# Two cross attentions in one Trainium2 kernel: score matmuls that name only the filled rows, and no clearing of the stacks

## The chip, the core and the metric

One core of a Trainium2 chip runs the whole program. The metric is device microseconds of one execution, here the median of three. The core has TensorE for matmuls (PE in the profile; its weight loads stand apart as PEld), VectorE (DVE), ScalarE (ACT), GpSimd (POOL) and the queue of SyncE (SP), which issues the transfers of the DMA engines. Each engine works through its own list of instructions in order; they wait for each other on semaphores.

## What is computed

The reference is a stack of four layers, each a cross attention and a feed-forward part, on x of 8 batches x 256 tokens x 128 channels with a context of the same shape. The change touches the attention of the third layer (8 heads of 16 channels, called L2 here) and of the fourth (16 heads of 8 channels, called L3). The fourth, cut to its core:

```
qh = (q @ Wq.T + bq).reshape(B, Qlen, N_HEADS, HEAD_DIM).transpose(0, 2, 1, 3)
kh = (k @ Wk.T + bk).reshape(B, Klen, N_HEADS, HEAD_DIM).transpose(0, 2, 1, 3)
vh = ...
score = jnp.einsum('bhqd,bhkd->bhqk', qh, kh) / np.sqrt(HEAD_DIM).astype(np.float32)
score = jnp.where(kv_mask[:, None, None, :], score, jnp.float32(-10000.0))
attn = jax.nn.softmax(score, axis=-1)
out = jnp.einsum('bhqk,bhkd->bhqd', attn, vh)
return out.transpose(0, 2, 1, 3).reshape(B, Qlen, D_MODEL) @ Wo.T + bo
```

The third has no mask and the same form.

## The kernel before

`stage_cross_attention` builds both attentions. A score is a float32 product of 16 or 8 channels. The kernel writes each float32 as three bf16 parts and lets one bf16 matmul sum the six products of parts that matter: it stacks the parts along the contraction. A stack has R = 6 x D rows (D channels per head: 96 rows for L2, 48 for L3) and then some extra rows: three rows in which the negated maxima of the scores stand on the query's side and ones on the key's side, so that the second score matmul gives the score less its maximum, and for L3 three more that carry the mask. `ROWS` is 99 for L2 and 54 for L3.

A stage has two blocks, with a barrier of all engines between them (and another stage, `norm_and_transpose`, before them).

The first block prepares. TensorE projects queries, keys and values (L1523, L1524, L1527), four batches a turn, two turns. VectorE first prepares the mask in L3 (L1485: cast of the mask bytes, 128x2048; L1487 to L1492: five operations of 8x256 on the mask rows, which a transfer brings), adds the output bias to the stream (L1495), and then adds the biases of the projections (L1499, L1501 or L1503, L1506) and computes the parts' rests (L1511, L1514). ScalarE rounds to the parts (L1475, L1478). The queue of SP writes constant rows of the stack to memory (L1437, L1438), then the parts (24 transfers, L1448), then for L3 the mask's rows (L1453), waits for all these and for the clears (`sp.wait_ge(rows_clear, 1)`, L1456), and loads the first three batches' stacks into the buffers `qs` and `ks` (three each, L1419). GpSimd clears these six buffers (L1463), for L2 the partitions from 96 on, for L3 all 128, and then sets the columns of ones and zeros in the three value buffers `val` (L1467, L1468). The clears are there because the score matmuls read all 128 partitions of `qs` and `ks`, of which the loads fill 99 or 54.

The second block loops over the eight batches, three stages deep: in the same slot TensorE scores batch b (L1644, 128 queries x 256 keys, two per head), scores batch b-1 again the other way round with the maxima (L1654, two per head) and multiplies its exponentials with the values (L1630, groups of four heads, each in 32 columns of the array, float32), and projects the output of batch b-2 in four output steps (L1680 twice, L1684, L1688, at heads 1, 5, 9 and 13 of L3). VectorE takes the maxima (L1583) and splits them in parts (L1556 to L1562); TensorE turns these (L1669, twice a batch); they travel through memory to the rows R to R+2 of `qs` (L1709, L1711). ScalarE takes the exponentials (L1614). Score banks and exponential banks are double. The order on each engine is written out by hand in `tensor_slot`, `vector_slot` and `scalar_slot`, head by head. L1669 is 24 columns wide for L2 and 128 for L3. The other transposes and output matmuls of both stages use all 128 rows and columns of the array.

Of the kernel before, what the change touches and what calls it, by code (L numbers as in the profile page):

```python
# [16 lines left out]
P = 128  # L17
B, L = 8, 256
# [34 lines left out]
class Kit:  # L53
# [37 lines left out]
    def sem(self, name):  # L91
        found = self.nc.alloc_semaphore(name=name)
        self.sems.append(found)
        return found
# [1283 lines left out]
def stage_cross_attention(k, tag, H, stream, norm, masked):  # L1378
# [12 lines left out]
    nc, w = k.nc, k.w  # L1391
    D, S = P // H, 4
    R, HL, HB, G = 6 * D, H * L, H // 2, H // 4
    ROWS = R + (6 if masked else 3)
    SLOTS = (0, 0, 0, 1, 1, 2), (0, 1, 2, 0, 1, 0)
    LATE = 1 if H > 8 else 0
    PAD = 96 if ROWS > 96 else 0
    SCALE = float(D) ** -0.5
    stack = nc.dram_tensor(f"{tag}_stack", [B, 2, ROWS * HL], BF16).ap()
    maxima = nc.dram_tensor(f"{tag}_maxima", [B, 2, 6 * HB * P], BF16).ap()  # L1400
# [1 line left out]
    RING = 3  # L1402
    NP = 8
    BS, BE, BV, B_MAX, B_OUT = (2, 3), (5, 6), (7, 0), 1, 4
    STEP = H // 4
    tt, ts, cp = nc.vector.tensor_tensor, nc.vector.tensor_scalar, nc.vector.tensor_copy
    with ExitStack() as local:
# [3 lines left out]
        sem = lambda n: k.sem(f"{tag}_" + n)  # L1411
        each = lambda n, c: [sem(f"{n}{j}") for j in range(c)]

        stacked, rows_clear = each("stacked", RING), sem("rows_cleared")

        def load(sp, b):

# [4 lines left out]
        with ExitStack() as early:  # L1422
# [11 lines left out]
            with nc.Block() as block:  # L1434
                @block.sync
                def _(sp):
                    sp.dma_start(stack[:, 0, R * HL:ROWS * HL].rearrange("b (r c) -> b r c", c=HL), k.d["stack_fill"][0:1, 0:ROWS - R, 0:HL].to_broadcast([B, ROWS - R, HL])).then_inc(fill, 16)  # L1437
                    sp.dma_start(stack[:, 1, R * HL:(R + 3) * HL].rearrange("b (r c) -> b r c", c=HL), k.d["stack_fill"][1:2, 0:3, 0:HL].to_broadcast([B, 3, HL])).then_inc(fill, 16)  # L1438
                    if masked:
                        sp.dma_start(mrow[:], k.d["mask_rows"]).then_inc(fill, 16)  # L1440
                    with sp.Fori(0, B // S) as i:
                        turn = bass.ds(i * S, S)
                        for n in range(3):
                            sp.wait_ge(part_r[n], (i + 1) * S)
                            for side, of_slot in enumerate(SLOTS):
                                for j in range(6):
                                    if of_slot[j] == n:
                                        sp.dma_start(stack[turn, side, j * P * L:(j + 1) * P * L].rearrange("b (p t) -> p b t", t=L),  # L1448
                                                     parts[:, turn, n, side * L:(side + 1) * L]).then_inc(wrote, 16)
                    if masked:  # L1450
                        sp.wait_ge(const_r, 1)
                        for j in range(3):
                            sp.dma_start(stack[:, 1, (R + 3 + j) * HL:(R + 4 + j) * HL].rearrange("b (h t) -> b h t", h=H), mpart[:, j, :].unsqueeze(1).to_broadcast([B, H, L])).then_inc(fill, 16)  # L1453
                    sp.wait_ge(fill, 16 * (6 if masked else 2))
                    sp.wait_ge(wrote, B // S * 16 * 12)
                    sp.wait_ge(rows_clear, 1)  # L1456
                    for b in range(RING):
                        load(sp, b)

                @block.gpsimd  # L1460
                def _(pool):
                    for x in qs + ks:
                        ins = nc.gpsimd.memset(x[PAD:P, :], 0.0)  # L1463
                    ins.then_inc(rows_clear, 1)
                    for n, x in enumerate(val):
                        pool.wait_ge(rows_clear, n + 1)
                        nc.gpsimd.memset(x[:, :, :, 0:1], 1.0)  # L1467
                        nc.gpsimd.memset(x[:, :, :, 1:32], 0.0).then_inc(rows_clear, 1)  # L1468

                @block.scalar  # L1470
                def _(act):
                    with act.Fori(0, B // S) as i:
                        for s in range(S):
                            act.wait_ge(qk_r, i * S + s + 1)
                            nc.scalar.copy(part(i * S + s, 0), qk[s][:]).then_inc(part_r[0], 1)  # L1475
                        for s in range(S):
                            act.wait_ge(rest_r, i * S + s + 1)
                            nc.scalar.copy(part(i * S + s, 1), rest[s][:]).then_inc(part_r[1], 1)  # L1478

                @block.vector  # L1480
                def _(v):
                    order = Order(k, v, "dve")
                    v.sem_inc(v_r, S)
                    if masked:
                        order.mark(cp(mask[:], w["mask_bytes"][:]))  # L1485
                        v.wait_ge(fill, 48)
                        order.mark(cp(mfloat[:], mrow[:]))  # L1487
                        order.settle()
                        order.mark(ts(mfloat[:], mfloat[:], -1.0, 1.0, ALU.mult, ALU.add))
                        order.settle()  # L1490
                        for j, c in enumerate(bf16_parts(-1e4 * np.sqrt(np.float32(D)))):
                            ins = ts(mpart[:, j, :], mfloat[:], c, None, ALU.mult)  # L1492
                        ins.then_inc(const_r, 1)
                    order.close()
                    tt(stream[:], stream[:], w[f"{tag}_bo"][:].unsqueeze(1).to_broadcast([P, NT, P]), ALU.add)  # L1495
                    with v.Fori(0, B // S) as i:
                        for s in range(S):
                            v.wait_ge(qk_ps, i * S + s + 1)
                            ts(qk[s][:, 0:L], k.bank[s][:, 0:L], w[f"{tag}_bq"][:, 0:1], None, ALU.add)  # L1499
                            if masked:  # L1500
                                nc.vector.scalar_tensor_tensor(qk[s][:, L:2 * L], k.bank[s][:, L:2 * L], w[f"{tag}_bk"][:, 0:1], mask[:, bass.ds((i * S + s) * L, L)], ALU.add, ALU.mult).then_inc(qk_r, 1)  # L1501
                            else:
                                ts(qk[s][:, L:2 * L], k.bank[s][:, L:2 * L], w[f"{tag}_bk"][:, 0:1], None, ALU.add).then_inc(qk_r, 1)  # L1503
                        for s in range(S):
                            v.wait_ge(v_ps, i * S + s + 1)
                            ins = tt(all_v[:, bass.ds((i * S + s) * T2, T2), :], k.bank[4 + s][:, 0:L].rearrange("p (t d) -> p t d", t=T2),  # L1506
                                     w[f"{tag}_bv"][:].unsqueeze(1).to_broadcast([P, T2, P]), ALU.add)
                            ins.then_inc(v_r, 1)
                        for s in range(S):
                            v.wait_ge(part_r[0], i * S + s + 1)  # L1510
                            tt(rest[s][:], qk[s][:], part(i * S + s, 0), ALU.subtract).then_inc(rest_r, 1)  # L1511
                        for s in range(S):
                            v.wait_ge(part_r[1], i * S + s + 1)
                            tt(part(i * S + s, 2), rest[s][:], part(i * S + s, 1), ALU.subtract).then_inc(part_r[2], 1)  # L1514

                @block.tensor
                def _(pe):
                    pe.wait_ge(ctx_in, 16)
                    for i in range(B // S):
                        for s in range(S):  # L1520
                            b = i * S + s
                            pe.wait_ge(v_r, b + 1)
                            nc.tensor.matmul(k.bank[s][:, 0:L], w[f"{tag}_wq"][:], flat(xnT[:, b * T2:(b + 1) * T2, :]), start=True, stop=True)  # L1523
                            nc.tensor.matmul(k.bank[s][:, L:2 * L], w[f"{tag}_wk"][:], ctxT[:, b, :], start=True, stop=True).then_inc(qk_ps, 1)  # L1524
                        for s in range(S):
                            for j in range(T2):
                                ins = nc.tensor.matmul(k.bank[4 + s][:, j * P:(j + 1) * P], ctxT[:, i * S + s, j * P:(j + 1) * P], w[f"{tag}_wv"][:], start=True, stop=True)  # L1527
                            ins.then_inc(v_ps, 1)
# [104 lines left out]
        def tensor_slot(pe, i, s, e, out):  # L1633
            mm = nc.tensor.matmul
            for h in range(H):
                if e is not None and h == LATE:
                    turn_maxima(pe, number(i, e), e, 1)
                if s is not None:
# [2 lines left out]
                        pe.wait_ge(stacked[s % RING], (i + s // RING) * 32 + 32)  # L1641
                    have(pe, mx_r, b * H + h + 1 - len(BS))
                    for j in range(2):
                        ins = mm(k.bank[BS[h % 2]][:, j * L:(j + 1) * L], q[:, h * L + j * P:h * L + (j + 1) * P], kk[:, h * L:(h + 1) * L], start=True, stop=True)  # L1644
                    ins.then_inc(s_ps, 1)
                    if h == HB + 1:
                        turn_maxima(pe, b, s, 0)
                if e is not None:
# [2 lines left out]
                        pe.wait_ge(nrow[h // HB][e % RING], (i + e // RING) * 16 + 16)  # L1651
                    have(pe, ex_r, b * H + h + 1 - len(BE))
                    for j in range(2):
                        ins = mm(k.bank[BE[h % 2]][:, j * L:(j + 1) * L], kk[:, h * L + j * P:h * L + (j + 1) * P], q[:, h * L:(h + 1) * L], start=True, stop=True)  # L1654
                    ins.then_inc(e_ps, 1)
                    if h == 0:
                        pe.wait_ge(val_r, b + 1)
# [247 lines left out]
```

## Time and profile before

| | us |
|---|---|
| median of 3 runs | 1612.17 |
| lowest and highest | 1611.86, 1614.38 |
| profiled execution, its span | 1610.7 |
| L2: preparation | 863.0 to 901.0 |
| L2: loop | 901.0 to 992.0 |
| L3: normalising and transposing | 1074.6 to 1085.2 |
| L3: preparation | 1085.2 to 1145.1 |
| L3: loop | 1145.1 to 1301.9 |

Over the whole span TensorE is busy 79%, VectorE 50%, ScalarE 44%, GpSimd 19%. Since a barrier stands between the blocks, such a share is a mean over parts with different limits; each stretch has to be read by itself, with the table that gives busy times by stretch, and then the timelines of the engines in it. In a timeline a row is one instruction or several alike in a row (x3), with their first start and the time to the end of the last; in brackets stands how long the engine was idle before and what released it. A row of queue SP (SPq) tells when transfers were issued, not when they landed. The granted clock of TensorE (PEclk) is 1.00 at 2.4 GHz and 0.50 at 1.2 GHz.

### The profile page before, as it was taken

Reading aid. Unit: us, or ns where it says so; the run is one execution under the profiler, and the core shown is the slowest. Engines: PE = TensorE matmul, PEld = TensorE weight load, DVE = VectorE, ACT = ScalarE, POOL = GpSimd, SP = SyncE. Lnnn points to the kernel's source line nnn. Section 1 sums busy time; section 2 is a strip of 40 time slices with the busy share of each in tenths; the row PEclk is TensorE's granted clock in tenths of the full one; section 3 lists DMA queues with packets and bytes.
Section 4 is the critical chain, followed back from the end, with each engine's and each line's share of the span. In section 5 each row is a group of like instructions: output and inputs, shape, how many; then the busy total and the mean of one; then the engine's idle time right before and its main releaser. Section 6 shows DMA issues by size and latency. Waiting matters only on the chain. (4 is left out here: it accounts for less than half of the span.)

```text
span 1610.7 us, 26502 instructions
## 1 busy us (share of the span) xinstructions
PE 1271.3 (79%) x7998; PEld 960.1 (60%) x8002; DVE 799.0 (50%) x3017; ACT 709.2 (44%) x1602; POOL 308.1 (19%) x570
## 2 busy tenths in 40 slices
PE   4744499999999997999974575742488848999998
PEld 3532266666666666999963243532144437998997
DVE  3465665553755537112138685369577657111111
ACT  1326467576675753433422352312155634444432
POOL 1110025154251543000005001635000050000000
PEclk9875699999999997999997697966599968999999
DMA  4240000000000000000033420013411000000000
GB/s 129 68 169 0 7 7 1 4 4 0 7 0 0 0 0 1 1 0 0 0 130 110 161 84 2 0 37 111 123 49 47 25 0 1 1 0 0 0 0 26
DMA packets 49027, 52.64 MB, mean 33 GB/s; under 512 B 6786, under 2 KB 43788, under 8 KB 47564
## 3 DMA queue, kind: packets, MB, share of 16 engines
q1 hardware_dynamic: 48956, 51.85, 10.1%
q8 instruction: 26, 0.43, 0.1%
q14 instruction: 45, 0.37, 0.1%
HBM read 37.71 MB, written 14.91 MB: 33 GB/s over the span
## 5 line engine op out<-in xcount | busy, mean ns | idle before, releaser
L1083 DVE SCALAR_TENSOR_TENSOR x_stream<-bank,e_gate_now,x_stream 128x128 f32 x288 | 81.1, 344 | 357.4 <-PE bank L1129 338.0
L1111 ACT ACTIVATE e_h<-bank,w_L_b 128x512 f32<-128x512 f32 x160 | 106.4, 689 | 152.2 <-PE bank L1161 152.2
L1614 ACT ACTIVATE L_prob<-bank 128x512 f32<-128x512 f32 x192 | 112.6, 602 | 117.2 <-PE bank L1654 115.8
L1129 PE MATMUL bank<-w_L_W,e_h 128*128 128x128 f32 x1280 | 155.3, 280 | 4.8 <-DVE x_stream L1083 2.8
L1129 PEld LDWEIGHTS bank<-w_L_W,e_h 128*128 128x128 f32 x1280 | 152.1, 195 | 9.5 <-DVE x_stream L1083 3.2
L1583 DVE TENSOR_REDUCE L_nmax<-bank 128x2 f32<-128x512 f32 x192 | 123.2, 683 | 27.2 <-PE bank L1644 26.0
L810 DVE CUSTOM_DVE_ANT_0 ca_sm<-bank,ca_bar 128x128 f32<-128x128 f32 (+1 forms) x256 | 81.1, 353 | 109.6 <-ACT ca_prob L853 105.4
L1111 ACT ACTIVATE e_h<-bank 128x512 f32<-128x512 f32 x128 | 76.4, 599 | 114.1 <-PE bank L1161 108.0
L1644 PE MATMUL bank<-L_ks,L_qs 128*128 128x256 bf16 x384 | 81.5, 299 | 53.2 <-DMA L_ks<-L_stack 43.8
L1159 PE MATMUL bank<-e_x_high,e_first_high 128*128 x288 | 119.8, 416 | 1.0 <-DVEq L1060 1.0
L1129 PEld LDWEIGHTS bank<-down_w,e_h 128*128 128x128 f32 x1024 | 118.6, 192 | 2.2
L1129 PE MATMUL bank<-down_w,e_h 128*128 128x128 f32 x1024 | 118.8, 275 | 0.0
L1160 PE MATMUL bank<-e_x_low,e_first_high 128*128 x288 | 113.9, 395 | 0.0
L1161 PE MATMUL bank<-e_x_high,e_first_low 128*128 x288 | 113.7, 395 | 0.0
L860 ACT COPY ca_pT<-bank 128x384 f32<-128x384 f32 x128 | 61.3, 479 | 65.4 <-PE bank L904 64.9
L1644 PEld LDWEIGHTS bank<-L_ks,L_qs 128*128 128x128 bf16 x384 | 31.5, 102 | 84.7 <-DMA L_ks<-L_stack 44.2
L916 PE MATMUL bank<-ca_pT,ca_v 128*64 128x256 f32 x256 | 79.9, 404 | 0.0
L1654 PE MATMUL bank<-L_qs,L_ks 128*128 128x256 bf16 x384 | 74.6, 281 | 5.1 <-DMA L_qs<-L_maxima 2.5
L897 PE MATMUL bank<-ca_k,ca_q 128*128 128x256 f32 x256 | 76.5, 380 | 0.0
L917 PE MATMUL bank<-ca_pT,ca_v 128*64 128x256 f32 x256 | 73.8, 379 | 0.0
L84 POOL TENSOR_TENSOR tick<-eps 1x1 f32<-1x1 f32 x128 | 24.1, 188 | 253.8 <-DVE ca_rden L773 252.1
L765 POOL TENSOR_SCALAR ca_prob<-ca_prob,ca_rden,ca_zc 128x256 f32<-128x256 f32 x128 | 70.2, 549 | 0.0
(339 smaller groups left out, 2498.8 us busy)
## 6 DMA issues: line engine op xcount, KB each, us to landing
L_stack<-L_parts SPq DMA_DIRECT2D x48, 256.0 KB, 3.0
w_L_W<-in_L_W SPq DMA_DIRECT2D x2, 2560.0 KB, 12.6
L_qs<-L_stack SPq DMA_DIRECT2D x8, 432.0 KB
L_ks<-L_stack SPq DMA_DIRECT2D x8, 432.0 KB
L_qs<-L_stack SPq DMA_DIRECT2D x8, 396.0 KB
L_ks<-L_stack SPq DMA_DIRECT2D x8, 396.0 KB
up_w<-in_L_up_w SPq DMA_DIRECT2D x1, 2048.0 KB, 8.1
down_w<-in_L_down_w SPq DMA_DIRECT2D x1, 2048.0 KB, 12.5
```

The costliest lines, as they stand in the source:

```text
L810: ins = nc.vector.tensor_tensor_reduce(out=sm[m][:, a:b], in0=k.bank[2 + g % NS][:, a:b], in1=bar[s][:, a:b], scale=1.0, scalar=2 * NEG, o ...
L897: mm(bank[:, P:3 * P], q[s][:, h, P:2 * P], kk[s][:, h // 2, :], start=True, stop=True).then_inc(s_ps, 1)
L916: mm(o, val[s][:, 0, h * D:(h + 1) * D], r[:, P:3 * P], start=True, stop=False)
L1083: ins = nc.vector.scalar_tensor_tensor(xt, k.bank[DOWNS[e % ND]][:, t * P:(t + 1) * P], gate_now[:, t, e:e + 1], xt, ALU.mult, ALU.add)
L1111: nc.scalar.activation(h[e % 2][:, c, :], k.bank[UPS[u % NU]][:], act_fn, bias=w["L3_b1"][:, u:u + 1] if bias else 0.0).then_inc(act_r, 1)
L1129: ins = nc.tensor.matmul(o, h[e % 2][:, c, t * P:(t + 1) * P], second[:, e, c * P:(c + 1) * P], start=(c == 0), stop=(c == 3 and not gated))
L1159: nc.tensor.matmul(hidden, high, turn(x_high), start=True, stop=False)
L1160: nc.tensor.matmul(hidden, high, turn(x_low), start=False, stop=False)
L1161: nc.tensor.matmul(hidden, low, turn(x_high), start=False, stop=True).then_inc(up_ps, 1)
L1583: nc.vector.tensor_reduce(nmax[s % RING][:, 2 * h:2 * h + 2], k.bank[BS[h % 2]][:].rearrange("p (t l) -> p t l", t=2), AX.X, ALU.max, nega ...
L1614: nc.scalar.activation(flat(prob[h % NP][:]), k.bank[BE[h % 2]][:], ACT.Exp, scale=SCALE).then_inc(ex_r, 1)
L1644: ins = mm(k.bank[BS[h % 2]][:, j * L:(j + 1) * L], q[:, h * L + j * P:h * L + (j + 1) * P], kk[:, h * L:(h + 1) * L], start=True, stop=True)
```

## The change

The score matmuls name the rows 0 to `ROWS` of the buffers in place of all 128, so the partitions behind them are never read. The six clears go, and with them the semaphore of the clears, the wait on it ahead of the loads, and the waits between the value buffers' own clears. Nothing else changes: the loads filled only these rows before, too, and the value buffers are set as before.

```diff
-    PAD = 96 if ROWS > 96 else 0
...
-        stacked, rows_clear = each("stacked", RING), sem("rows_cleared")
+        stacked = each("stacked", RING)
...
-                    sp.wait_ge(rows_clear, 1)
...
-                    for x in qs + ks:
-                        ins = nc.gpsimd.memset(x[PAD:P, :], 0.0)
-                    ins.then_inc(rows_clear, 1)
-                    for n, x in enumerate(val):
-                        pool.wait_ge(rows_clear, n + 1)
+                    for x in val:
                         nc.gpsimd.memset(x[:, :, :, 0:1], 1.0)
-                        nc.gpsimd.memset(x[:, :, :, 1:32], 0.0).then_inc(rows_clear, 1)
+                        nc.gpsimd.memset(x[:, :, :, 1:32], 0.0)
...
-                        ins = mm(k.bank[BS[h % 2]][:, j * L:(j + 1) * L], q[:, h * L + j * P:h * L + (j + 1) * P], kk[:, h * L:(h + 1) * L], start=True, stop=True)
+                        ins = mm(k.bank[BS[h % 2]][:, j * L:(j + 1) * L], q[0:ROWS, h * L + j * P:h * L + (j + 1) * P], kk[0:ROWS, h * L:(h + 1) * L], start=True, stop=True)
...
-                        ins = mm(k.bank[BE[h % 2]][:, j * L:(j + 1) * L], kk[:, h * L + j * P:h * L + (j + 1) * P], q[:, h * L:(h + 1) * L], start=True, stop=True)
+                        ins = mm(k.bank[BE[h % 2]][:, j * L:(j + 1) * L], kk[0:ROWS, h * L + j * P:h * L + (j + 1) * P], q[0:ROWS, h * L:(h + 1) * L], start=True, stop=True)
```

On GpSimd, in the preparation of L3, the list of instructions before (L_qs, L_ks and L_val are the three buffers of each kind):

```order
-L1463 MEMSET L_qs 128x4096 x3
-L1463 MEMSET L_ks 128x4096 x3
-L1467 MEMSET L_val 128x32 [waits L3_rows_cleared]
-L1468 MEMSET L_val 128x32x31
-L1467 MEMSET L_val 128x32 [waits L3_rows_cleared]
-L1468 MEMSET L_val 128x32x31
```

The two rows of the value buffers come once more for the third. After the change these six rows stand first in the block, and the two above them are gone. The list of every other engine keeps its instructions and their order.

## Rows read from the trace of the kernel before

**Rows 1.** Busy time by stretch: start:end, length, PE, PEld, DVE, ACT, POOL, PEclk, DMA.
```profile
1085.20:1114.05 28.85, 6.04 (x33) 5.40 (x34) 28.09 (x19) 2.47 (x4) 25.39 (x12) 0.65 0.05 21
1114.05:1145.10 31.05, 7.15 (x32) 5.98 (x30) 14.73 (x33) 7.32 (x12) 0.79 (x2) 0.61 0.85 248
```
**Rows 2.** One batch in L3's loop (same columns), and waits over four batches.
```profile
1201.12:1218.90 17.78, 14.78 (x144) 8.71 (x144) 12.92 (x32) 10.37 (x21) 0.43 (x1) 1.00 0.20 53
```
```profile
DVE L_nmax L1583 <- PE bank L1644: 6.2, 8, 0.8
```
**Rows 3.** Timeline of VectorE in L3's preparation: start, duration, engine, line, operation.
```profile
1085.35 4.46 DVE L1485 CAST L_mask<-mask_bytes 128x2048 f32<-128x2048 uint8 x1 [1.88 <-PEq L673]
1090.35 3.04 DVE L1487 CAST L_mfloat<-L_mrow 8x256 f32<-8x256 uint8 x1 [0.55 <-DMA L_mrow<-in_mask_rows]
1093.43 3.56 DVE L1489 TENSOR_SCALAR L_mfloat<-L_mfloat 8x256 f32<-8x256 f32 x1
1097.02 10.75 DVE L1492 TENSOR_SCALAR L_mpart<-L_mfloat 8x256 bf16<-8x256 f32 x3
1107.70 2.27 DVE L1495 TENSOR_TENSOR x_stream<-x_stream,w_L_bo 128x2048 f32<-128x2048 f32 x1
1109.89 0.47 DVE L1499 TENSOR_SCALAR L_qk<-bank,w_L_bq 128x256 f32<-128x256 f32 x1
```
**Rows 4.** Timeline of VectorE in L3's loop, small operations in a chain.
```profile
1208.88 0.17 DVE L1558 TENSOR_TENSOR L_nrest<-L_nmax,L_nparts 128x16 f32<-128x16 f32 x1
1209.09 0.17 DVE L1560 CAST L_nparts<-L_nrest 128x16 bf16<-128x16 f32 x1
```
**Rows 5.** Timeline of GpSimd in L3's preparation.
```profile
1085.21 11.63 POOL L1463 MEMSET L_qs<- 128x4096 bf16 x3 [3.92 <-POOLq L673]
1096.80 10.84 POOL L1463 MEMSET L_ks<- 128x4096 bf16 x3
...
1108.75 0.15 POOL L1467 MEMSET L_val<- 128x32 f32 x1
1108.81 0.93 POOL L1468 MEMSET L_val<- 128x992 f32 x1
```
**Rows 6.** The line of the clears in L3: durations in ns, min/median/max.
```profile
L1463 POOL MEMSET L_qs<- x3: 3512/3647/4592, 1085.2 to 1093.2; 128x4096 bf16 x3
```
**Rows 7.** Timeline of L2's preparation: VectorE's addition, GpSimd's clears, first load.
```profile
867.79 2.29 DVE L1495 TENSOR_TENSOR y_stream<-y_stream,w_L_bo 128x2048 f32<-128x2048 f32 x1 [4.99 <-PEq L673]
...
872.89 5.29 POOL L1463 MEMSET L_ks<- 32x2048 bf16 x3
...
895.76 0.34 SPq L1419 DMA_DIRECT2D L_qs<-L_stack  x1
```
**Rows 8.** Timeline of TensorE in L3's loop, around a transpose (rows*columns used).
```profile
1192.50 0.22 PE L1669 MATMUL bank<-w_ident_bf,L_nparts 128*128 128x128 bf16 x1
...
1192.55 0.38 PE L1644 MATMUL bank<-L_ks,L_qs 128*128 128x256 bf16 x2
...
1192.77 0.27 PE L1654 MATMUL bank<-L_qs,L_ks 128*128 128x256 bf16 x1
```
**Rows 9.** Timeline of TensorE in the last feed-forward part, a matmul of 10 rows.
```profile
1400.64 0.48 PE L1131 MATMUL bank<-w_L_b,e_gateT 10*128 10x128 f32 x2
1401.06 0.38 PE L1129 MATMUL bank<-w_L_W,e_h 128*128 128x128 f32 x1
```
**Rows 10.** Timeline of TensorE in L2's loop, around the same transpose.
```profile
937.66 0.22 PE L1669 MATMUL bank<-w_ident_bf,L_nparts 128*24 128x128 bf16 x1
...
937.82 0.39 PE L1644 MATMUL bank<-L_ks,L_qs 128*128 128x256 bf16 x2
```
**Rows 11.** The page's first line.
```profile
span 1610.7 us, 26502 instructions
```
**Rows 12.** Timeline of TensorE in L2's loop at the lower granted clock.
```profile
910.20 0.64 PE L1654 MATMUL bank<-L_qs,L_ks 128*128 128x256 bf16 x2
...
910.62 0.63 PE L1644 MATMUL bank<-L_ks,L_qs 128*128 128x256 bf16 x2
```

## The prediction

> **What bounds the kernel now.** I read the views in this order: the table by stretches, the timelines of GpSimd and VectorE in the two stretches that the change touches, and then TensorE's timeline in the loops. One core, four engines in a chain of stages with a barrier between them; so a stage is worth what its own last engine does, and the averages of the page say little. The change touches two stages. The one with 8 heads (L2) comes first, the one with 16 heads (L3) later, and each has a preparation (projections, splitting into parts, writing the stack to memory, loading it back) and a loop over the eight batches. In the table [rows 1] the reader is to see two things. From 1085.2 to 1114.05 VectorE is busy 28.09 of 28.85 us and GpSimd 25.39, while TensorE does 6.04 and the DMA engines 5%: something on VectorE holds this stretch. From 1114.05 to 1145.1 the DMA engines are busy 85%: the stack is written and read back, and transfers hold it. In the loop, after 1145.1, TensorE is busy 14.78 of the 17.78 us of a batch and VectorE 12.92 [rows 2]: neither is full, they hand work to each other.
>
> What holds the first stretch is the finding of this case. VectorE works through a short chain there: cast the mask bytes (L1485), wait for the mask rows, and then five operations on 8 partitions x 256 (L1487, L1489, three of L1492), then one addition on 128x2048 (L1495), and only then the first bias addition (L1499) [rows 3]. The five are tiny, and they take 3.04, 3.56 and 10.75/3 = 3.58 us each. A like operation with no GpSimd work beside it takes 0.17 us and follows its predecessor by 0.20 to 0.21 [rows 4]; it is 16 columns wide and not 256, and I come back to that. GpSimd meanwhile runs the six clears of 128x4096 from 1085.21 to 1107.64 [rows 5], 3.51 us at the least and mostly 3.65 [rows 6]. The five durations are those of the clears, and the fifth small operation ends as the last clear does (1107.77 against 1107.64). So each small operation waits on VectorE until one clear ends, slips in, and the next clear starts. The larger cast shows it too: it lasts 4.46 us, of which 1085.35 to about 1088.72 is the first clear (1085.21 + 3.51), which leaves 1.09 us of its own work, and the second clear is 4.59 us long, 1.08 more than the first [rows 6]. They take turns; nothing else makes six durations match. L1495, the addition of two tensors, is not held: 2.27 us here after the clears, 2.29 in L2 in the middle of them [rows 3, 7].
>
> **The change, part by part.** *The six clears of L3 go.* What stays on GpSimd are the six small ones of the value buffers, 0.93 us each for the wide ones [rows 5] and 0.15 for the narrow, together 3 x 1.08 = 3.2 us; they now stand at the start of the block, from 1085.21. They can hold the mask cast, in the worst case for all of 3.2 us: 1085.35 + 3.2 + 1.09 = 1089.6. VectorE then waits for the mask rows, which land at 1090.35 by the trace [rows 3]. So the cast stays covered by that transfer, and the cover has 0.7 us left in the worst case. The landing is what is late next: the 0.55 us wait of today becomes one of 0.7 to 3.9.
>
> From 1090.35 the five small operations run free. Their price has two bounds. From below: a clear that had let one in is 3.647 - 3.512 = 0.135 us longer [rows 6], 5 x 0.135 = 0.7 us. From above: L1499, 256 columns wide on all 128 partitions and read from PSUM, takes 0.47 us [rows 3], 5 x 0.47 = 2.4. I take 0.21 each, the spacing of [rows 4], since the five also wait for each other as those do: 5 x 0.21 = 1.05. Then L1495 and its successor as now, 1109.89 - 1107.70 = 2.19. L1499 starts at 1090.35 + 1.05 + 2.19 = 1093.6 in place of 1109.89: **16.3 us earlier**, with 15.0 and 16.7 as the ends. TensorE's 6.04 us of that stretch hold nothing up (its second turn waits for VectorE), ScalarE waits for VectorE, and the queue of SP waits for ScalarE's parts. The writes of the stack begin at 1114.05 and are held by the transfers; 16 us earlier the DMA engines are free, since all that they move in the stretch before is its 5% at the start (the stack's filling rows and the mask rows, which land at 1090.35). So the whole rest moves as one piece.
>
> The Trainium skill, page "SBUF — State Buffer", section "Who interferes with whom", says that VectorE's copies, casts and operations with a scalar can take the port pair that GpSimd uses, that whoever issues first has it for a whole instruction, and that an operation with two SBUF inputs is held only by a GpSimd instruction that reads. The trace has both halves of it (3.58 us beside the clears for the small ones, 2.29 against 2.27 us for L1495). By its "whoever issues first" the value clears, now first in the block, could hold the mask cast; in the sum this is the worst case above and costs nothing.
>
> *The six clears of L2 go, and the loads' wait.* They end at 878.2 [rows 7], the value clears 2 us later; the loads start at 895.76, behind the stack's writes. VectorE's work beside them is L1495 and operations that read PSUM, and is not held. 15 us of cover: 0 us. In L3 the wait on the queue of SP is for clears that end at 1107.64, and it stands behind the waits for the stack's writes, which only begin at 1114.05: 0 us too.
>
> *The matmuls name 99 rows (L2) and 54 rows (L3).* They stream 256 columns in either case: 0.11 us each [rows 8]. The trace has a matmul of 10 rows, L1131, whose two passes and the way back to 128 rows take 1401.06 - 1400.64 = 0.42 us [rows 9]; two passes at the rate of their neighbours would be 0.22. So fewer rows make a matmul no faster, and coming to or from it costs something. What it is, L2 and L3 show side by side. The small transpose L1669 is 24 columns wide in L2 and 128 in L3. In L3 the next L1644 follows 1192.55 - 1192.50 = 0.05 us behind it [rows 8], in L2 937.82 - 937.66 = 0.16 us [rows 10]: **0.11 us** for going back from a matmul that uses a quarter of the array's columns to one that uses all. I take the same for rows. Which numbers of rows pay is not in the trace: 128 do not, 10 do. I take 99 as the whole array and 54 as a part. So L2 pays nothing (if 99 paid as well, its four output steps per batch would: 8 x 4 x 0.11 = 3.5 us). In L3 each batch has two L1669 and four output steps (L1680 twice, L1684, L1688) that use all 128 rows, among score matmuls of now 54: six ways back, and one way in that no wait covers (the other ways in stand behind waits for VectorE or ScalarE, or behind L1630, which uses 32 columns and changes now too). 7 x 0.11 = 0.77 us per batch, 8 batches: 6.2 us of TensorE.
>
> How much of it is on the path? In a batch of 17.78 us TensorE is busy 14.78, so 3.0 us of it is waiting, and over four batches VectorE waits for L1644 8 times and 6.2 us [rows 2], twice a batch, where three or more matmul groups come in a row. Elsewhere L1644 is done before VectorE asks for it. Some ways back lie in these bursts, some delay the exponentials, some fall into slack. I take half, **3.0 us**, with 0 and 6.2 as ends; and if each costs what L1131 shows, 0.20 us, the upper end is 7 x 0.20 x 8 = 11.2.
>
> The Trainium skill, page "TensorEngine Tiling (Array Packing)", section "Key Properties", says that changing the tiling mode drains TensorE, and has a tile of 64 rows beside that of 128, which speaks against this change: 54 rows would go by the former, 99 by the latter. By the rule alone every one of some 12 changes per batch would have its drain; by the rows only those that no wait covers cost time.
>
> **The sum.** -16.3 + 3.0 = -13.3 us. The profiled execution spans 1610.7 us [rows 11], 1.5 below the median of 1612.17; the difference carries over: 1612.17 - 13.3 = 1598.9 us.
>
> **The rivals.**
> *Changes of mode are dearer.* All on the path, at 0.11 or at 0.20 us: -16.3 + 6.2 to 11.2, so 1602 to 1607. For it speaks L1131, the only matmul of few rows; against it the 3 us of waiting per batch.
> *They cost nothing.* TensorE's waiting takes them all: 1612.2 - 16.3 = 1595.9. Against it stand the two waits of VectorE per batch.
> *The small operations are slow of themselves.* If 8 partitions or the types made them slow, nothing is won and the 3 us remain: 1615, with the loss of the changes of mode. Against it speaks that their durations follow the clears one by one.
> *TensorE's clock falls in the loop of L3, and it ends slower.* If matmuls of 54 rows keep the granted clock at its lower level (0.50 in the profile, 1.2 GHz), the loop gets longer. At that level a score matmul takes (910.62 - 910.20)/2 = 0.21 us [rows 12], twice that of [rows 8]. A batch would have 64 x 0.1 = 6.4 us more in its scores, and of the other 14.78 - 64 x 0.11 = 7.7 us of its work some 5 more: 11 us, of which its 3.0 us of waiting absorb less than a third: 8 us per batch, seven warm batches, 56 us, so 1612 - 16 + 56 = 1652. It decides from two batches at the lower clock on. Against it: L1630, which fills 32 of the 128 columns, is in every batch, and the granted clock is 1.00 there [rows 2].
>
> **Chances.** The forecast with its own spread (1597 to 1601.5) has 0.60; dearer changes 0.18; costless ones 0.10; small operations slow of themselves 0.05; the clock 0.04; something not seen 0.03. Runs of this kernel differ by about 0.2%, 3.2 us, and less than that is no change. Faster by more: 0.60 + 0.18 + 0.10 + 0.02 = 0.90; within: 0.04; slower: 0.06. The range takes in the costless case and most of the dear one: 1595 to 1606.
>
> **What would show it.** Right: L1487, L1489 and L1492 (their lines move up) last about 0.2 us each, L1499 starts near 1093.6 us, the writes of the stack near 1097.8, the loop at 1128.8; in the loop of L3 the matmul after L1669 follows at 0.15 us and a batch takes about 18.1 us for 17.78; L2 as before to 0.2 us. Wrong: small operations that stay above 1 us with GpSimd idle; a granted clock under 0.9 after 1150 us; a batch over 18.6 us or score matmuls at another distance than 0.11 us.

## The result, and the profile after

The changed kernel takes **1656.96 us** (median of 4 runs, 1653.25 to 1663.75), the kernel before 1612.86 in the runs beside it. The ratio is 1.028 with a 95% interval of 1.0256 to 1.0304: slower by 44 us, where 13 us less was forecast. The profiled execution is the longest of the four and spans 1662.0 us, 51.3 more than that of before.

Line numbers from 1398 on are lower by 1 in the changed kernel, those from 1467 on by 6. First the part that went as forecast. VectorE in the preparation of L3, timeline, to be laid beside [rows 3]:

```profile
1087.84 1.93 DVE L1479 CAST L_mask<-mask_bytes 128x2048 f32<-128x2048 uint8 x1 [2.19 <-PEq L673]
1093.19 0.28 DVE L1481 CAST L_mfloat<-L_mrow 8x256 f32<-8x256 uint8 x1 [3.42 <-DMA L_mrow<-in_mask_rows]
1093.50 0.28 DVE L1483 TENSOR_SCALAR L_mfloat<-L_mfloat 8x256 f32<-8x256 f32 x1
1093.82 0.69 DVE L1486 TENSOR_SCALAR L_mpart<-L_mfloat 8x256 bf16<-8x256 f32 x3
1094.43 2.27 DVE L1489 TENSOR_TENSOR x_stream<-x_stream,w_L_bo 128x2048 f32<-128x2048 f32 x1
1096.63 0.47 DVE L1493 TENSOR_SCALAR L_qk<-bank,w_L_bq 128x256 f32<-128x256 f32 x1
```

The small operations take 0.28, 0.28 and 0.69/3 = 0.23 us where they took 3.04 to 3.58. From the mask cast to the first bias addition it is 1096.63 - 1087.84 = 8.8 us, before 1109.89 - 1085.35 = 24.5: **15.8 us won**. The cast is held a little by the value clears and covered by the mask rows' transfer: VectorE still waits 3.42 us for the rows behind it.

Now where the 51 us come from. Busy time by stretch. The columns are those of [rows 1]: length, PE, PEld, DVE, ACT, POOL, granted clock, DMA share, GB/s. Before, L3's loop:

```profile
1145.10:1301.20 156.10, 126.94 (x1152) 69.97 (x1152) 104.18 (x248) 82.81 (x168) 2.60 (x6) 0.94 0.15 41
```

The changed kernel, L2's loop, L3's loop and one batch of it:

```profile
900.50:991.40 90.90, 71.53 (x608) 40.95 (x608) 63.76 (x184) 43.12 (x88) 2.49 (x6) 0.89 0.18 63
...
1132.50:1352.40 219.90, 205.04 (x1152) 101.87 (x1152) 110.72 (x247) 86.63 (x168) 2.59 (x6) 0.54 0.11 29
...
1196.30:1223.30 27.00, 26.24 (x145) 13.53 (x144) 13.99 (x32) 10.96 (x21) 0.43 (x1) 0.50 0.13 36
```

The loop of L3 takes 219.9 us for 156.1, **63.8 more**, with the same count of matmuls, 1152. Its mean granted clock is 0.54 for 0.94. A batch takes 27.0 us at 0.50, the lower level (1.2 GHz), where [rows 2] had 17.78 at 1.00, and TensorE is busy 26.24 of it. So 63.8 - 15.8, and 1.9 from L2's loop (89.0 before), and 0.7 in the rest of L3's preparation, make 50.6 of the 51.3 us. The lower clock holds nearly all through L3's loop, but not quite: from 1298.8 to 1304.8 it is 1.00, then 0.50 again, and towards the loop's end, where TensorE has less to do, it rises once more.

What a change of mode costs (between matmuls that use the whole array and matmuls that use a part of it), in TensorE's timeline around the turns (rows*columns used). First the kernel before, at the lower clock:

```profile
1158.61 0.31 PE L1669 MATMUL bank<-w_ident_bf,L_nparts 128*128 128x128 bf16 x1
1158.72 0.63 PE L1644 MATMUL bank<-L_ks,L_qs 128*128 128x256 bf16 x2
```

The changed kernel, score matmuls among themselves at 0.50, a turn at 0.50, and a turn in its short stretch at 1.00, to be laid beside [rows 8, 10]:

```profile
1159.32 0.63 PE L1638 MATMUL bank<-L_ks,L_qs 54*128 54x256 bf16 x2
1159.74 0.63 PE L1648 MATMUL bank<-L_qs,L_ks 54*128 54x256 bf16 x2
...
1223.32 0.29 PE L1663 MATMUL bank<-w_ident_bf,L_nparts 128*128 128x128 bf16 x1
1223.54 0.60 PE L1638 MATMUL bank<-L_ks,L_qs 54*128 54x256 bf16 x2
...
1302.44 0.23 PE L1663 MATMUL bank<-w_ident_bf,L_nparts 128*128 128x128 bf16 x1
1302.60 0.39 PE L1638 MATMUL bank<-L_ks,L_qs 54*128 54x256 bf16 x2
```

At 0.50 the score matmul follows the turn at 0.22 us and not at 0.11, at 1.00 at 0.16 and not at 0.05: 0.11 us more at either level. Two score matmuls take 0.42 us, 0.21 each, as at the lower clock before [rows 12].

Who waited, over four batches (total us, times, longest). [rows 2] had 6.2 us and 8 times for the first:

```profile
DVE L_nmax L1577 <- PE bank L1638: 26.1, 44, 2.6
...
ACT L_prob L1608 <- PE bank L1648: 58.0, 53, 3.4
```

Now TensorE alone sets the pace.

### The profile page after: what moved, and what is told of

Read it like the earlier page. It is cut to its first block and busy times, and to the rows that moved or that the text cites. A ratio compares the mean times of both kernels' runs of the same rounds, so it can differ in the third digit from the quotient of the medians.

```text
span 1662.0 us, 26493 instructions
## 1 busy us (share of the span) xinstructions
PE 1353.6 (81%) x8002; PEld 993.0 (60%) x8002; DVE 788.5 (47%) x3017; ACT 713.6 (43%) x1602; POOL 276.3 (17%) x558
## 5 line engine op out<-in xcount | busy, mean ns | idle before, releaser
L1577 DVE TENSOR_REDUCE L_nmax<-bank 128x2 f32<-128x512 f32 x192 | 128.4, 688 | 60.8 <-PE bank L1638 59.7
L1638 PE MATMUL bank<-L_ks,L_qs 54*128 54x256 bf16 (+1 forms) x384 | 105.6, 372 | 48.6 <-DMA L_ks<-L_stack 44.8
L1648 PE MATMUL bank<-L_qs,L_ks 54*128 54x256 bf16 (+1 forms) x384 | 101.3, 362 | 5.1 <-DMA L_qs<-L_maxima 3.3
L1638 PEld LDWEIGHTS bank<-L_ks,L_qs 54*128 54x128 bf16 (+1 forms) x384 | 39.4, 121 | 88.1 <-DMA L_ks<-L_stack 45.2
L1624 PE MATMUL bank<-L_prob,L_val 128*32 128x256 f32 x768 | 76.4, 535 | 11.7 <-ACT L_prob L1608 11.7
L904 PE MATMUL bank<-w_ident,ca_prob 128*128 128x128 f32 x384 | 64.2, 276 | 7.6 <-POOL ca_prob L765 7.1
```

What stands on the lines that cost most here:

```text
L1577: nc.vector.tensor_reduce(nmax[s % RING][:, 2 * h:2 * h + 2], k.bank[BS[h % 2]][:].rearrange("p (t l) -> p t l", t=2), AX.X, ALU.max, nega ...
L1638: ins = mm(k.bank[BS[h % 2]][:, j * L:(j + 1) * L], q[0:ROWS, h * L + j * P:h * L + (j + 1) * P], kk[0:ROWS, h * L:(h + 1) * L], start=Tru ...
L1648: ins = mm(k.bank[BE[h % 2]][:, j * L:(j + 1) * L], kk[0:ROWS, h * L + j * P:h * L + (j + 1) * P], q[0:ROWS, h * L:(h + 1) * L], start=Tru ...
```

## The experiments

Theory 1: the rows that the score matmuls name hold the granted clock. Its number alone is theory 1a in some of the expectations. The rivals: the loop's earlier start after other idle times (theory 2), the changes of mode (1b), a cold start that is never overcome.

**The two halves apart.** The kernel before with the row slices alone, clears and waits kept (e1_rows_only):

```diff
-q[:, h * L + j * P:h * L + (j + 1) * P], kk[:, h * L:(h + 1) * L]
+q[0:ROWS, h * L + j * P:h * L + (j + 1) * P], kk[0:ROWS, h * L:(h + 1) * L]
```

> The kernel before with only the row half of the change: the score matmuls of both stages name 99 and 54 rows, the clears and the waits stay. Theory 1, the rows named hold TensorE's granted clock down in the loop of L3: the loop stays near 220 us with a granted clock of 0.50 (156 us before), the preparation keeps the 24.5 us to the first bias addition, and the time is 1612.9 + 64 + 2 = about 1678 us. Theory 2, the clock is low because the loop of L3 starts 15 us earlier after other idle times of TensorE: the preparation is as before here, so the loop is as before too, 156 to 160 us, and the time 1613 to 1617 us.

Measured 1670.94 us, ratio 1.0368 (1.035 to 1.0385). The mask chain is as slow as before, the loop nearly as slow as in the changed kernel (213.2 us for 219.9):

```profile
1084.47 4.46 DVE L1485 CAST L_mask<-mask_bytes 128x2048 f32<-128x2048 uint8 x1 [2.19 <-PEq L673]
...
1109.02 0.47 DVE L1499 TENSOR_SCALAR L_qk<-bank,w_L_bq 128x256 f32<-128x256 f32 x1
```
```profile
1144.30:1357.50 213.20, 196.65 (x1152) 98.44 (x1152) 110.03 (x247) 86.33 (x168) 2.61 (x6) 0.58 0.11 30
```

And the other half, 128 rows named, the clears behind VectorE's chain (e2_clears_later, the base of most of what follows):

```diff
-                    for x in qs + ks:
-                        ins = nc.gpsimd.memset(x[PAD:P, :], 0.0)
-                    ins.then_inc(rows_clear, 1)
-                    for n, x in enumerate(val):
-                        pool.wait_ge(rows_clear, n + 1)
+                    for x in val:
                         nc.gpsimd.memset(x[:, :, :, 0:1], 1.0)
-                        nc.gpsimd.memset(x[:, :, :, 1:32], 0.0).then_inc(rows_clear, 1)
+                        ins = nc.gpsimd.memset(x[:, :, :, 1:32], 0.0)
+                    ins.then_inc(rows_clear, 1)
+                    pool.wait_ge(rows_clear, 1)
+                    if masked:
+                        pool.wait_ge(const_r, 1)
+                    for x in qs + ks:
+                        ins = nc.gpsimd.memset(x[PAD:P, :], 0.0)
+                    ins.then_inc(rows_clear, 1)
```

(and `sp.wait_ge(rows_clear, 2)` ahead of the loads)

> The kernel before with all 128 rows named and all clears kept, but the value buffers are set first, and in L3 the six clears wait until VectorE has done its mask chain. Theory 1: the first bias addition of L3 stands 9 us behind the mask cast as in the changed kernel (24.5 before), the loop has its clock of 1.00 and its 156 us, and the time is 1612.9 - 15.7 = about 1597 us. Theory 2 (start of the loop): the loop is slow here too, about 1655 us. If the clears were not what held the small operations, 1613 us.

Measured 1597.54 us, ratio 0.9909 (0.9881 to 0.9937). GpSimd's timeline shows all six clears still there, only later; VectorE's next addition of two tensors runs beside them in 2.27 us:

```profile
1091.69 10.42 POOL L1470 MEMSET L_qs<- 128x4096 bf16 x3 [4.24 <-DVE L_mpart L1495]
1102.05 10.42 POOL L1470 MEMSET L_ks<- 128x4096 bf16 x3
```
```profile
1090.88 0.68 DVE L1495 TENSOR_SCALAR L_mpart<-L_mfloat 8x256 bf16<-8x256 f32 x3
1091.49 2.27 DVE L1498 TENSOR_TENSOR x_stream<-x_stream,w_L_bo 128x2048 f32<-128x2048 f32 x1
1093.69 0.47 DVE L1502 TENSOR_SCALAR L_qk<-bank,w_L_bq 128x256 f32<-128x256 f32 x1
```
```profile
1128.30:1284.20 155.90, 127.15 (x1152) 69.95 (x1152) 104.11 (x248) 82.86 (x168) 2.60 (x6) 0.95 0.15 41
```

So the slow loop comes with the row slices and without them it doesn't, wherever it starts: theory 2 falls. It is the position of the clears, not their presence, that costs 15.6 us.

**How many rows, and is it the mode.** On this base, with only L3's slices changed to 65, 96 and 64 rows (e3_rows65, e4_rows96, e5_rows64):

```diff
-q[:, ...], kk[:, ...]
+q[0:(65 if masked else P), ...], kk[0:(65 if masked else P), ...]
```

> As e2_clears_later, but the score matmuls of L3 name 65 rows (11 of them cleared), those of L2 all 128. By the transposes' and L1131's gaps, 54 rows pay a change of mode; 65 rows should be in the mode of 128 and pay none: the gap behind L1669 is 0.06 us and not 0.15. Theory 1a, the number of rows named sets the clock: clock 0.50 to 0.6, loop over 200 us, time 1645 to 1660 us. Theory 1b, the changes of mode between 64-row and 128-row matmuls set it: clock 1.00, loop 156 us, time 1597 us.

> As e3_rows65 with 96 rows named in L3. Theory 1a: between; since L2 with 99 rows lost its clock only for 3.4 us, mostly 1.00 here, loop 156 to 175 us, time 1597 to 1616 us. Theory 1b: 1597 us.

> As e3_rows65 with 64 rows named in L3 in place of 65: nearly the same number of rows, but the narrower mode. In the changed kernel at clock 0.50 the step from an output transpose to a score matmul takes 0.353 us and in e3_rows65 0.213. Theory 1a, the number of rows sets the clock: the clock pattern of e3_rows65 (0.866 over the run, loop 197 us) with the changes of mode on top, at most 14 per batch at 0.14 us, 16 us in all, of which some is hidden: 1635 to 1650 us. Theory 1b, the mode sets the clock: as 54 rows, 0.50 throughout, loop 213 to 220 us, 1650 to 1658 us.

The loops of L3, 65 rows, 96 rows, 64 rows:

```profile
1128.80:1325.50 196.70, 175.72 (x1152) 94.79 (x1152) 107.35 (x248) 85.12 (x168) 2.60 (x6) 0.65 0.12 33
```
```profile
1130.00:1287.50 157.50, 128.43 (x1152) 70.56 (x1152) 104.18 (x247) 82.88 (x168) 2.60 (x6) 0.93 0.15 41
```
```profile
1132.70:1321.00 188.30, 165.23 (x1152) 82.47 (x1152) 106.61 (x247) 84.33 (x168) 2.60 (x6) 0.74 0.13 34
```

The medians are 1633.42, 1597.68 and 1632.63 us. With 65 rows the clock goes up and down in the loop, and no change of mode was added. TensorE's timeline behind a turn at a clock of 1.00, with 65 rows and with 64:

```profile
1186.82 0.22 PE L1672 MATMUL bank<-w_ident_bf,L_nparts 128*128 128x128 bf16 x1
1186.88 0.38 PE L1647 MATMUL bank<-L_ks,L_qs 65*128 65x256 bf16 x2
```
```profile
1212.93 0.23 PE L1672 MATMUL bank<-w_ident_bf,L_nparts 128*128 128x128 bf16 x1
1213.09 0.39 PE L1647 MATMUL bank<-L_ks,L_qs 64*128 64x256 bf16 x2
```

The step is 0.06 us with 65 rows, as with 128, and 0.16 with 64, as with 54. So 64 rows have the mode of 54 and a clock near that of 65 (0.74 against 0.65, from one profile each; the 64-row runs spread from 1621 to 1634). The number of rows moves the clock, and the mode is not its cause: 1b falls. The expectation for 64 rows, that up to 16 us of mode changes come on top, doesn't show in the medians; a few us would lie within the spread of such runs. In all of these the rows above 54 hold zeros.

**Can it be held once it is up.** 54 rows in L3 on the same base, and TensorE kept busy ahead of both loops (e6_54_warm):

```diff
+                    pe.wait_ge(v_r, S + B)
+                    for _ in range(30):
+                        nc.tensor.matmul(k.bank[0][:, 0:L], w[f"{tag}_wq"][:], flat(xnT[:, 0:T2, :]), start=True, stop=True)
...
             def _(pe):
+                for _ in range(40):
+                    nc.tensor.matmul(k.bank[B_OUT][:, 0:P], w[f"{tag}_wo"][:], w[f"{tag}_wo"][:], start=True, stop=True)
                 tensor_slot(pe, 0, 0, None, None)
```

> 54 rows named in L3 (128 in L2), clears later as in e2_clears_later, and TensorE is kept busy ahead of both loops: 30 projections more once the values are out of their banks, and 40 matmuls of 128 columns more at the start of the loop's block, into banks that nobody reads then; the loop of L3 can start at a granted clock of 1.00. Theory 1 says that 54 rows can't hold the clock: it falls to 0.50 within the first batches and the loop takes over 205 us. The rival, that a clock of 1.00 holds once it is reached and the loop only never got there from its cold start: 1.00 throughout, loop near 150 us, time near 1595 us.

Measured 1664.11 us. The stretch of the added matmuls, then the start of L3's loop, in which VectorE's maxima hold the pace, and two stretches within its batches:

```profile
1120.00:1141.10 21.10, 19.98 (x131) 18.30 (x129) 1.26 (x5) 0.00 (x0) 1.93 (x3) 1.00 0.68 185
1141.10:1146.50 5.40, 3.38 (x20) 1.07 (x19) 4.89 (x9) 0.00 (x0) 0.00 (x0) 1.00 0.55 167
1146.50:1157.70 11.20, 9.67 (x39) 4.01 (x40) 9.98 (x23) 2.60 (x5) 0.00 (x0) 0.50 0.05 13
```
```profile
1198.00:1204.00 6.00, 4.58 (x44) 2.77 (x44) 4.24 (x13) 2.73 (x7) 0.00 (x0) 1.00 0.01 3
1205.00:1249.00 44.00, 43.24 (x243) 22.23 (x241) 22.32 (x49) 17.90 (x35) 0.86 (x2) 0.50 0.14 42
```

The loop starts at 1.00 and is at 0.50 from 1146.5 on. Three times within the loop it comes back to 1.00 for some 6 us, first from 1198 to 1204, and each time it is lost again; from 1205 to 1249 it is 0.50 with TensorE busy 43.24 of 44.0 us. The loop takes 212.9 us. In those 6 us TensorE waits 1.09 us for the exponentials, but this pause alone doesn't cost the clock: in e2_clears_later, with 128 rows, the same part of a batch has the same pause, TensorE is busy 4.37 of 6 us, and the clock is 1.00 there and behind it:

```profile
1189.60:1195.60 6.00, 4.37 (x46) 3.02 (x45) 4.13 (x12) 2.73 (x7) 0.00 (x0) 1.00 0.01 2
1195.60:1260.00 64.40, 54.01 (x529) 31.36 (x529) 47.58 (x113) 38.75 (x78) 1.30 (x3) 1.00 0.16 45
```

With 128 rows behind the same preamble (e8_warm_swap, below) the clock falls at the start too:

```profile
1139.30:1144.00 4.70, 2.98 (x18) 0.93 (x15) 4.33 (x8) 0.00 (x0) 0.00 (x0) 0.96 0.29 92
1144.00:1154.00 10.00, 8.29 (x33) 3.12 (x34) 9.15 (x22) 1.32 (x3) 0.00 (x0) 0.51 0.02 5
```
```profile
1154.00:1294.00 140.00, 113.45 (x1106) 64.97 (x1103) 90.35 (x220) 81.45 (x166) 2.59 (x6) 1.00 0.13 35
```

but there it is back at 1.00 from 1154 on. So it isn't that 54 rows only fail to raise a clock that started low, since they lose one that is up: the rival of the cold start falls.

**Half of the matmuls, and the other stage.** Only L1644 with 65 rows, L1654 with 128 (e10_first65); and in another kernel 65 rows in L2, L3 as in the base (e11_l2_65):

> As e3_rows65, but only the first score matmuls of L3 (L1644) name 65 rows; the second (L1654) name 128. All are in the same mode. If the number of rows sets the clock by how much of the work has few, this lies between e3_rows65 (loop 197 us) and e2_clears_later (156 us), nearer to the latter: 156 to 175 us. If any matmul of few rows brings the clock down, 190 us or more.

> e2_clears_later with L3 as before, and in L2 the score matmuls name only 65 of the 99 rows, so L2's result leaves out a part of each product, the maxima and the ones; it is for its time alone. If few rows lower the clock in any loop of this kind, L2's loop goes from 87 to 90 us at a clock of mostly 1.00 to over 100 us. If it is something of L3 alone, L2's loop stays within 86 to 91 us.

L3's loop with half of them at 65 rows:

```profile
1126.30:1285.00 158.70, 129.96 (x1152) 71.00 (x1152) 104.15 (x248) 82.88 (x168) 2.59 (x6) 0.92 0.14 40
```

It takes 158.7 us and the kernel 1595.44, near those with none (155.9, 1597.54). In L2, of the kernel with 65 rows there:

```profile
899.30:1014.60 115.30, 104.69 (x608) 55.74 (x608) 65.13 (x183) 44.08 (x88) 2.48 (x6) 0.56 0.14 50
```

115.3 us against 87.3 in the base, and 1617.7 us in all (1609 to 1627): the effect isn't peculiar to L3. Here the rows left out hold data, so zeros against data is not kept apart in this run, as it is in those of L3.

**The price of a change of mode at full clock.** The base, with a small matmul behind each turn and output step of L3 (e9_extra_modes):

```diff
+            if masked:
+                nc.tensor.matmul(k.bank[B_MAX][96:128, L:L + 32], w["ident_bf"][:, 0:32], w["ident_bf"][:, 0:32], start=True, stop=True)
```

> e2_clears_later (128 rows, full clock), and in L3 a matmul of 32 columns in the narrow mode, 32 columns streamed, is put behind each turn (L1669) and each output step, 48 in all, its result unused. It brings two changes of mode, about 0.22 us together by the rows on L1669 of L2, and about 0.03 us of its own: 12 us more work for TensorE in the loop. The prediction took half of such work to be on the path: the loop goes from 155.9 to about 162 us. If TensorE's waiting hides it: 156 us. If all is on the path: 168 us. By this run the changes of mode are priced at a granted clock of 1.00, which the changed kernel never has.

```profile
1128.20:1290.00 161.80, 137.31 (x1200) 73.18 (x1200) 104.16 (x247) 82.23 (x168) 2.59 (x6) 0.94 0.15 40
```

TensorE has 137.31 - 127.15 = 10.2 us more, and the loop is 5.9 longer: 58% of it on the path, where half was taken. The median is 1602.31 us, 4.8 above the base's. The added matmuls use few columns, not few rows. That the changed kernel never has a clock of 1.00, as the expectation says, is not so: near 1302 it has, and the step behind the turn there carries the same 0.11 us.

**Versions that beat both.** The base with the output bias added ahead of the mask cast, so that it fills part of the wait for the mask rows (e7_swap):

```diff
                     v.sem_inc(v_r, S)
+                    tt(stream[:], stream[:], w[f"{tag}_bo"][:].unsqueeze(1).to_broadcast([P, NT, P]), ALU.add)
                     if masked:
...
-                    tt(stream[:], stream[:], w[f"{tag}_bo"][:].unsqueeze(1).to_broadcast([P, NT, P]), ALU.add)
```

> e2_clears_later, and the output bias is added (L1495) ahead of the mask chain, inside the wait for the mask rows, not behind it. VectorE idles 3.4 us there in the changed kernel and the addition takes 2.27: the first bias addition comes 2.2 us earlier, 1597.5 - 2.2 = 1595.3 us. If the preparation is held by something else, no change against e2_clears_later.

1593.38 us, ratio 0.9885 (0.9868 to 0.9902), the fastest median of all. The interval overlaps that of e2_clears_later, so by the medians alone the gain of the swap is likely and not shown. In the profiles the first bias addition stands 6.5 us behind VectorE's first operation of the block, and 9.0 in e2_clears_later. The matmuls ahead of the loops, added to it (e8_warm_swap):

> e7_swap with TensorE kept busy ahead of both loops as in e6_54_warm, all 128 rows named. In e2_clears_later the loop of L3 runs its first 28 us, and that of L2 its first 24 us, at 0.50, where a batch of L3 takes about 16 us for its first two scores and turns and then 17.8. If both start at 1.00: about 4 to 8 us less in L3 and 2 to 5 in L2, so 1583 to 1589 us. If the granted clock falls again in the 6 us wait for the loads, nothing: 1595 us.

1605.3 us: a miss. The loops took 86.7 and 154.6 us for 89.0 and 155.6, little more than 3 us won together, since the clock fell at L3's start all the same. And the matmuls were too many: L2's loop started at 908.2 for 900.6, and L3's 144.3 us after the end of L2's for 136.5, so 15.4 us were lost. Fewer might pay; that wasn't tried. Last, e7_swap with the L2 half of the change (e12_swap_l2_99):

> e7_swap with the L2 half of the change: no clears in L2 and 99 rows named there, L3 at 128 rows with its clears behind the mask chain. The changed kernel's loop of L2 took 90.8 us and the rows-only kernel's 89.8, against 87.3 to 89.9 in the kernels with 128 rows. If 99 rows cost what these suggest, 0 to 2 us: 1593.4 to 1595.4 us; if the L2 half costs nothing, 1593.4 us.

1594.86 us, ratio 0.9895 (0.9878 to 0.9911), against 0.9885: no difference that these runs can tell. Its loop of L2 takes 90.6 us; with 99 rows the profiles show 89.8 to 90.9, with 128 rows and nothing added ahead of the loop 87.3 to 90.1. A cost of 1 us or so is likely and not shown.

## Why the prediction was wrong

*The clears on VectorE's path:* right, 16.3 us forecast, 15.8 in the profile, 15.6 between medians (e2_clears_later against 1613.15). The five small operations take 1.24 us together for 1.05 forecast; the first bias addition stands 8.8 us behind the start of the cast and not 8.2. The value clears, now first in the block, hold the cast (1.93 us for its own 1.09), at no cost, within what the prediction allowed for. In e2_clears_later the cast is held longer, 3.79 us, and is still over before the mask rows land. The prediction drew this from the Trainium skill, page "SBUF — State Buffer", section "Who interferes with whom", and the trace agrees.

*L2's clears and the loads' wait at nothing:* right. L2's loop starts at 900.5 us for 900.9, so the loads there follow the stack's writes as before. 99 rows: within 2 us.

*Changes of mode:* 3.0 us forecast. The price of one, 0.11 us behind a turn, is right at both levels of the clock, and so is the choice that 54 rows pay it (64 do, 65 don't). The share on the path, half, is near the 5.9 of 10.2 us of e9_extra_modes, at 1.00. How much they cost the changed kernel as a whole, beside the clock, stays open.

*The step that failed* is that the sum puts the granted clock at nothing: it prices L3's loop at the 1.00 of [rows 2] and adds 3.0 us. The runs showed the loop at a mean of 0.54 and 63.8 us longer. The prediction had this rival, with its place and price (8 us a batch, 1652 us; measured 9.2 us a batch and 1657), and gave it 0.04, with one reason against it: "L1630, which fills 32 of the 128 columns, is in every batch, and the granted clock is 1.00 there". That row is about columns, in a batch whose score matmuls all named 128 rows. The change is about rows, and for rows the trace of before had nothing but L1131, 32 matmuls of 10 rows among many hundreds of 128. Where the nearest row differs in the very thing that changes, it is no evidence, and a rival of 56 us should have kept a chance that moves the range. Why the clock goes by the rows named stays open; the runs show that it does.

TensorE is busy 26.24 of 27.00 us at 0.50 here and was busy 14.78 of 17.78 at 1.00 [rows 2], so busy time by itself doesn't tell which clock it gets. The Trainium skill, page "TensorE: Matmul & The Clock Gate", says in Part 1 that the clock ratio follows how busy the engine has recently been; the measurement decides. The same page's table in "Why this matters for your kernels" has a matmul of 32 rows take the time of one of 128. At equal clock the trace agrees, for 54 rows (0.21 us with 54 and with 128, both at 0.50); over the loop it does not, since the clock is not equal.

## What to carry to other kernels

Do not narrow the contraction of matmuls to its filled rows to save clears without a look at the granted clock: the rows of zeros cost no time on TensorE (0.21 us for 54 rows and for 128 at the same clock), and with 54 rows named the loop lost 64 us, while 96 rows named in L3 or 99 in L2 cost less than 2 us by the medians. Look instead at what a clear stands beside: a long GpSimd memset can stretch each short VectorE copy or operation with a scalar to its own length, which shows as small operations with the duration of the memsets. Move it, and keep it.

## What the runs showed of the hardware

The granted clock of L3's loop followed the number of rows named, at the same count and width of matmuls and with only zeros in the extra rows: mean 0.54 to 0.58 with 54 rows, 0.65 and 0.74 with 65 and 64, 0.93 with 96, 0.95 with 128, and 0.92 when half of the score matmuls named 65. With 54 rows a clock of 1.00 was lost at the start of the loop and three times within it; with 128 rows it stayed at 1.00 through the same part of a batch with TensorE no busier.

A score matmul that names 64 rows or 54 follows a turn of 128 rows by 0.16 us at a clock of 1.00, one that names 65 or 128 by 0.05 to 0.06.

Under low clocks the time of one kernel spreads more: 1653 to 1664 us for the changed kernel and 1621 to 1634 for 64 rows, against 1609 to 1614 of before.
